# Mixture-of-experts stage: gates applied inside the experts, outputs added in DRAM, a shorter last stage

**Profile.** The page is one execution under the profiler, slowest core; times in us unless marked ns, Lnnn a source line. Parts: engine busy times, 40 slices in busy tenths (PEclk is TensorE's granted clock), DMA queues, the critical chain, the costliest instruction groups (busy, mean ns, idle before and its releaser), DMA issues. The chain is left out here.

```text
span 1374.5 us, 19434 instructions
## 1 busy us (share of the span) xinstructions
PE 1194.8 (87%) x6246; PEld 997.2 (73%) x6246; DVE 886.2 (64%) x1988; ACT 725.4 (53%) x1279; POOL 239.2 (17%) x293
## 2 busy tenths in 40 slices
PE   4687969759999999999999999999646999999960
PEld 2465656747877778787788788788536999999960
DVE  4535343578776567877566877755665777777747
ACT  3424343637667333767433566733324777777744
POOL 1110101000000000000000000000014656666623
PEclk9788888979999999999999999999757999999985
DMA  7201000000000000000000000060560111111144
GB/s 262 70 0 46 1 24 0 24 24 1 1 0 1 32 16 8 1 0 1 32 8 11 6 0 1 1 245 31 183 215 24 47 46 42 42 42 42 46 135 133
DMA packets 45481, 63.46 MB, mean 46 GB/s; under 512 B 7201, under 2 KB 35555, under 8 KB 45283
## 3 DMA queue, kind: packets, MB, share of 16 engines
q1 hardware_dynamic: 40244, 50.52, 11.2%
q0 software_dynamic: 4416, 12.06, 2.9%
q10 hardware_dynamic: 754, 0.03, 0.0%
HBM read 50.21 MB, written 12.39 MB: 46 GB/s over the span
## 5 line engine op out<-in xcount | busy, mean ns | idle before, releaser
L77 PE MATMUL x_psum<-x_s_lo,x_kq_hi 128*128 128x512 f32 (+1 forms) x312 | 126.0, 404 | 8.0 <-PEq L241 4.3
L77 PE MATMUL x_psum<-x_p_lo,x_v_hi 128*128 128x512 f32 (+1 forms) x312 | 124.4, 399 | 0.0
L78 PE MATMUL x_psum<-x_s_hi,x_kq_lo 128*128 128x512 f32 (+1 forms) x312 | 123.4, 396 | 0.0
L79 PE MATMUL x_psum<-x_p_hi,x_v_hi 128*128 128x512 f32 (+1 forms) x312 | 123.3, 395 | 0.0
L78 PE MATMUL x_psum<-x_p_hi,x_v_lo 128*128 128x512 f32 (+1 forms) x312 | 123.3, 395 | 0.0
L79 PE MATMUL x_psum<-x_s_hi,x_kq_hi 128*128 128x512 f32 (+1 forms) x312 | 123.2, 395 | 0.0
L1186 DVE CUSTOM_DVE_ANT_0 x_e<-x_psum,x_rsb,x_rs 128x512 f32<-128x512 f32 (+1 forms) x117 | 86.4, 747 | 48.9 <-PE x_psum L79 47.9
L1036 POOL TENSOR_TENSOR x_sq<-x_sq 128x512 f32<-128x512 f32 x12 | 15.5, 1291 | 578.4 <-ACT x_sq L1022 578.4
L77 PE MATMUL e_bank<-e_w_lo,e_g_hi 128*128 128x256 f32 x368 | 107.7, 293 | 0.1
L77 PE MATMUL e_bank<-e_xT_lo,e_w_hi 128*128 128x256 f32 x368 | 105.0, 285 | 2.3 <-DVE e_xT_lo L1915 1.4
L78 PE MATMUL e_bank<-e_xT_hi,e_w_lo 128*128 128x256 f32 x368 | 104.7, 284 | 0.0
(11 more groups left out here) (353 smaller groups left out, 3284.1 us busy)
## 6 DMA issues: line engine op xcount, KB each, us to landing
w<-in_w SPq DMA_DIRECT2D x16, 1024.0 KB, 12.5
w<-scratch_results SPq DMA_DIRECT2D x8, 512.0 KB, 7.8
x_rsb<-scratch_thin_inv SPq DMA_DIRECT2D x12, 256.0 KB, 3.9
x_rsb<-scratch_thin_rs SPq DMA_DIRECT2D x9, 256.0 KB, 3.9
h_x<-in_x SPq DMA_DIRECT2D x4, 512.0 KB, 6.0
sT<-in_xT SPq DMA_DIRECT2D x4, 512.0 KB, 7.2
h_w<-in_mlp_w SPq DMA_DIRECT2D x2, 1024.0 KB, 10.3
scratch_x<-h_x SPq DMA_DIRECT2D x4, 512.0 KB, 3.3
```

Of the source, the lines that this page charges most:

```text
L77: pe.matmul(out, w_hi, x_lo, start=start, stop=False)
L78: pe.matmul(out, w_lo, x_hi, start=False, stop=False)
L79: return pe.matmul(out, w_hi, x_hi, start=False, stop=stop)
```

**Old kernel.**

| | us |
|---|---|
| runs of the kernel: median (lowest, highest) | 1377.22 (1376.03, 1378.42) |
| the profiled execution, its own time | 1376.68 |
| its span in the profile | 1374.5 |
| from the end of routing's VectorE chain to TensorE's first work on an expert tile | 1037.85 to 1043.89 |
| one expert tile, in the loop | 12.1 |
| last output of the experts written by VectorE | 1327.88 |
| last stage: first load issued | 1333.72 |
| last ScalarE operation ends; its tiles are then stored | 1371.16 |

**Reference program.**

```
logits = x @ router_w + router_b + expert_bias
probs  = softmax(logits)                       # 8 experts
top_v, top_i = top_k(probs, 2);  top_v = top_v / (sum(top_v) + 1e-9)
gates[token, top_i] = top_v                    # zero elsewhere
out = sum over experts e of gates[:, e] * (gelu(x @ W1[e] + B1[e]) @ W2[e] + B2[e])
x   = layernorm(x + out)                       # no weights, eps 1e-5
```

**Change tried.** The experts stage now multiplies its outputs by the gates and adds them up in DRAM; the last stage only loads, norms and stores.

- A row of `x2` in DRAM gets two more values, the two gates of the token (258 values, 1032 B). They are stored with a third DMA of `route`, of 2048 pieces of 8 B. A second new DMA stores `x2` to a new tensor `totals` too.
- `route` leaves `which`, for each place, whether it is the token's first or second choice, and `row_of` now names the token's row, or a spare row for an empty place. Three DVE steps are new at its end; the two gate products are no longer steps of the chain.
- In `experts` the gather brings the gates. DVE picks the right one (`picked`, `weight`), multiplies the bias by it (`weighed`, once for each half), and multiplies and adds in the operation that empties PSUM. The scatter adds to `totals` (`compute_op=ALU.add`), and each tile's scatter waits for that of the tile before. `take` waits for `weight` too.
- SP loads `totals` (four DMAs of 512 KB) inside `experts`, when the last scatter has landed. The early load of `x2` is gone.
- `combine` is replaced by `last_norm`: factors for tiles 0 to 9 and then for 10 to 15; ACT applies them to tiles 0 to 12, DVE to 13 to 15; four stores.

The diff, cut to its core (semaphores, names and the arguments `earlier` of the calls of `give` are left out: the tile before the one given is waited for, in all tiles but the first):

```diff
@@ route @@
             for e in range(NE):
                 sp.dma_start(w2[:, e], io["w2"][e].rearrange("(c p) f -> p c f", p=P)).then_inc(ld_e, 16)
 
+            rows = io["x2"].rearrange("(t p) d -> p t d", p=P)
             sp.wait_ge(x2_ok, NT)
-            sp.dma_start(io["x2"].rearrange("(t p) d -> p t d", p=P), x2[:]).then_inc(kept, 16)
-            sp.wait_ge(kept, 16)
+            sp.dma_start(rows[:, :, 0:D], x2[:]).then_inc(kept, 16)
+            sp.dma_start(io["totals"][0:T].rearrange("(t p) d -> p t d", p=P), x2[:]).then_inc(kept, 16)
+            sp.wait_ge(gates_ok, TOP)
+            sp.dma_start(rows[:, :, D:], gate_rows[:]).then_inc(kept, 16)
+            sp.wait_ge(kept, 16 * 3)
...
-            pool.iota(spare_i[:], pattern=[[P, PLACES]], base=TOP * T + 1, channel_multiplier=1).then_inc(consts, 1)
+            pool.iota(spare_i[:], pattern=[[P, PLACES]], base=T + 1, channel_multiplier=1).then_inc(consts, 1)
...
             for i in range(TOP):
-                k.step(v.tensor_tensor(gate[:, i], gate[:, i], red[:], ALU.mult))
+                v.tensor_tensor(gate_rows[:, :, i], gate[:, i], red[:], ALU.mult).then_inc(gates_ok, 1)
...
             k.step(v.tensor_scalar(token_of[:], found_i[:], T - 1, None, ALU.bitwise_and))
-            k.step(v.tensor_tensor(row_of[:], found[:], empty[:], ALU.add))
+            k.step(v.tensor_scalar(which[:, :, 0], found[:], float(T), None, ALU.is_lt))
+            k.step(v.tensor_scalar(which[:, :, 1], found[:], float(T), None, ALU.is_ge))
+            k.step(v.scalar_tensor_tensor(out=folded[:], in0=which[:, :, 1], scalar=-float(T), in1=found[:], op0=ALU.mult, op1=ALU.add))
+            k.step(v.tensor_tensor(row_of[:], folded[:], empty[:], ALU.add))
@@ experts @@
+    W = D + TOP
...
-        xg = [room[:, i].rearrange("p (s d) -> p s d", s=SH) for i in range(2)]
+        flat = sT[:].rearrange("p c t -> p (c t)")
+        xg = [flat[:, (6 * CH + i * SH * W):(6 * CH + (i + 1) * SH * W)].rearrange("p (s d) -> p s d", s=SH) for i in range(1)]
+        xg.append(flat[:, 0:SH * W].rearrange("p (s d) -> p s d", s=SH))
...
+        picked, weight, weighed = sb("picked", [P, SH, TOP]), sb("weight", [P, 2, SH]), sb("weighed", [P, SH, D])
...
             sp.wait_ge(w1_hi_ok, TILES * FP)
             sp.wait_ge(w1_lo_ok, TILES * FP)
-            sp.dma_start(shared["rows_back"], io["x2"].rearrange("(t p) d -> p t d", p=P)).then_inc(shared["ld_back"], 16)
+            sp.wait_ge(y_out[0], 16 * SH * (TILES // 2 + 1))
+            sp.wait_ge(y_out[1], 16 * SH * (TILES // 2))
+            totals = io["totals"][0:T].rearrange("(t p) d -> p t d", p=P)
+            for c in range(NC):
+                sp.dma_start(shared["rows_back"][:, c * TPC:(c + 1) * TPC], totals[:, c * TPC:(c + 1) * TPC]).then_inc(shared["loaded"][c], 16)
...
                 if not first:
                     pool.wait_ge(xT_mm, i - 1)
+                    pool.wait_ge(weight_ok, i - 1)
...
-            def give(i, slot):
+            def give(i, slot, earlier=None):
                 pool.wait_ge(y_ok, SH * i + 1)
+                if earlier is not None:
+                    pool.wait_ge(y_out[1 - slot], 16 * SH * earlier)
...
-                    pool.indirect_dma_start(out=io["results"], out_offset=bass.IndirectOffsetOnAxis(rows[:, slot * SH + s:slot * SH + s + 1], 0),
-                                            in_=y[slot][:, s], in_offset=None).then_inc(y_out[slot], 16)
+                    pool.indirect_dma_start(out=io["totals"], out_offset=bass.IndirectOffsetOnAxis(rows[:, slot * SH + s:slot * SH + s + 1], 0),
+                                            in_=y[slot][:, s], in_offset=None, compute_op=ALU.add).then_inc(y_out[slot], 16)
...
                 v.tensor_tensor(xT_lo[:, slot].rearrange("p c n -> p (c n)"), bank[0][:],
                                 xT_hi[:, slot].bitcast(F32).rearrange("p c n -> p (c n)"), ALU.subtract).then_inc(xT_lo_ok, 1)
+                v.tensor_tensor(picked[:], xg[slot][:, :, D:], which[:, bass.ds(i * SH, SH)], ALU.mult).then_inc(picked_ok, 1)
+                v.wait_ge(picked_ok, i + 1)
+                v.tensor_reduce(weight[:, slot], picked[:], AX_X, ALU.add).then_inc(weight_ok, 1)
...
+                    v.wait_ge(weight_ok, i + 1)
+                    v.tensor_scalar(weighed[:, s], b2[:, bass.ds(ex * D, D)], weight[:, slot, s:s + 1], None, ALU.mult).then_inc(weighed_ok, 1)
+                    v.wait_ge(weighed_ok, i * SH + s + 1)
                     v.wait_ge(y_mm, i * SH + s + 1)
                     if s == 0 and not warm_up:
                         v.wait_ge(y_out[slot], 16 * SH * n)
-                    v.tensor_tensor(y[slot][:, s], bank[3 + s][:, 0:D], b2[:, bass.ds(ex * D, D)], ALU.add).then_inc(y_ok, 1)
+                    v.scalar_tensor_tensor(out=y[slot][:, s], in0=bank[3 + s][:, 0:D], scalar=weight[:, slot, s:s + 1],
+                                           in1=weighed[:, s], op0=ALU.mult, op1=ALU.add).then_inc(y_ok, 1)
@@ the last stage: combine goes, last_norm comes @@
+def last_norm(nc, io, shared):
+    x2, loaded = shared["rows_back"], shared["loaded"]
+    SPLIT = 10
+    GROUPS = [(0, 5), (5, 10), (10, 13), (13, 16)]
...
+        @block.sync
+        def _(sp):
+            out = io["out"].rearrange("(t p) d -> p t d", p=P)
+            for i, (a, b) in enumerate(GROUPS):
+                if i < 3:
+                    sp.wait_ge(out_act, b)
+                else:
+                    sp.wait_ge(out_dve, b - a)
+                sp.dma_start(out[:, a:b], x2[:, a:b]).then_inc(stored, 16)
+            sp.wait_ge(stored, 16 * len(GROUPS))
+
+        @block.scalar
+        def _(act):
+            for t in range(GROUPS[2][1]):
+                act.wait_ge(norm_ok, 1 if t < SPLIT else 2)
+                act.activation(x2[:, t], x2[:, t], ACT.Identity, bias=nb[:, t:t + 1], scale=rs[:, t:t + 1]).then_inc(out_act, 1)
+
+        @block.vector
+        def _(v):
+            k = Chain(v, vchain)
+            for first, end in ((0, SPLIT), (SPLIT, NT)):
+                sl = slice(first, end)
+                for t in range(first, end):
+                    if t == first or t % TPC == 0:
+                        v.wait_ge(loaded[t // TPC], BEFORE + 16)
+                    k.mark(v.bn_stats(stats[:, t], x2[:, t]))
+                v.wait_ge(vchain, k.base + k.n)
+                for t in range(first, end):
+                    k.mark(v.bn_aggr(mv[:, t], stats[:, t]))
+                v.wait_ge(vchain, k.base + k.n)
+                k.step(v.tensor_scalar(nb[:, sl], mv[:, sl, 1], EPS_LN, None, ALU.add))
+                rsqrt_steps(v, k, rs[:, sl], nb[:, sl], tmp[:, sl])
+                v.scalar_tensor_tensor(out=nb[:, sl], in0=mv[:, sl, 0], scalar=-1.0, in1=rs[:, sl], op0=ALU.mult,
+                                       op1=ALU.mult).then_inc(norm_ok, 1)
+            v.wait_ge(norm_ok, 2)
+            for t in range(GROUPS[3][0], NT):
+                v.tensor_scalar(x2[:, t], x2[:, t], rs[:, t:t + 1], nb[:, t:t + 1], ALU.mult, ALU.add).then_inc(out_dve, 1)
@@ kernel @@
-    for name, shape in (("x1", (T, D)), ("x2", (T, D)), ("results", (TOP * T + ROWS, D)),
+    for name, shape in (("x1", (T, D)), ("x2", (T, D + TOP)), ("totals", (T + ROWS, D)),
```

More of the change, by code:

```diff
@@ L1539, in route @@
         column_is = sb("column_is", [P, KT, PLACES], F32R)
-        found, empty = sb("found", [P, PLACES]), sb("empty", [P, PLACES])
+        gate, gate_rows = sb("gate", [P, TOP, NT]), sb("gate_rows", [P, NT, TOP])
+        found, empty, folded = sb("found", [P, PLACES]), sb("empty", [P, PLACES]), sb("folded", [P, PLACES])
         found_i = sb("found_i", [P, PLACES], I32)
@@ L1848, in _ @@
                     take(i + 2, slot)
-                    give(i - 1, 1 - slot)
+                    give(i - 1, 1 - slot, it)
             weights(TILES - 3)
             take(TILES - 1, 0)
-            give(TILES - 4, 1)
+            give(TILES - 4, 1, (TILES - 3) // 2)
             for i in range(TILES - 2, TILES):
                 weights(i)
-                give(i - 1, (i - 1) % 2)
-            give(TILES - 1, 0)
+                give(i - 1, (i - 1) % 2, i // 2)
+            give(TILES - 1, 0, TILES // 2)
             pool.wait_ge(y_out[0], 16 * SH * (TILES // 2 + 1))
@@ L2029, in _ @@
         @block.sync
         def _(sp):
-            for c in range(NC):
-                for k in range(TOP):
-                    results = io["results"][k * T:(k + 1) * T].rearrange("(t p) d -> p t d", p=P)
-                    sp.dma_start(yk[:, k, chunk(c)], results[:, chunk(c)]).then_inc(loaded[c], 16)
             out = io["out"].rearrange("(t p) d -> p t d", p=P)
-            for c in range(NC):
-                sp.wait_ge(out_ok, (c + 1) * TPC)
-                sp.dma_start(out[:, chunk(c)], x2[:, chunk(c)]).then_inc(stored, 16)
@@ L2039, in _ @@
-            sp.wait_ge(stored, 16 * NC)
+            for i, (a, b) in enumerate(GROUPS):
[5 more added lines that the diff above has]
```

(33 more changed lines are left out.)

22 lines of the change are left out of this document (9 added, 13 removed).

**Predicted.** TensorE was taken to bound the expert loop and a serial tail of waits the end. The tail's 19.2 us less 0.7 (routing) and 0.2 (first gather) gave 18.3 off 1376.68: 1358.4 us, own range 1356 to 1361.5.

**Effect.** The kernel now needs 1.2% less time.

The changed kernel took 1359.34 us (median of four runs, 1357.32 to 1360.82) against 1376.62 us of the kernel before (1374.14 to 1378.42): a ratio of 0.9875, 95% interval 0.9854 to 0.9895, 17 us less. A second group of runs gave 0.9861 (0.9846 to 0.9876). The forecast was 1358.4 us.

What follows compares the result with a forecast made beforehand.

Steps and rivals of the forecast that it cites:

- The tail: End stage, from the last output on: scatter, load, norm and store would end at 1355.3 us, saving 19.2 us.
- first group: End stage, VectorE: statistics, aggregates and chain for tiles 0 to 9 would give their factors at 1344.0 us.
- second group: End stage, VectorE: the remaining norm factors would take 2.1 + 0.6 + 2.6 us, until 1349.3.
- The price of the adding: Last scatter of the end: adding would lengthen its landing by 1.3 us, between nothing and 2.8.
- The meeting of the engines: End of the experts' block: SP's early loads take 2.6 us off the path, the meeting taking place beside the load.
- Routing: End of VectorE's routing chain: three more steps cost 0.7 us; the added stores cost nothing, by 4 us.
- The first gather: Start of the experts, where TensorE waits: rows of 1032 B instead of 1024 cost 0.2 us.
- rival 3: Routing: the gates' small pieces end the block, 1372 us at four times the time per piece, 1360 at twice; chance 0.04.
- VectorE in the loop: Expert loop: 1.0 us of added VectorE work per tile is covered by 1.3 us of waits, costing nothing.
- Rival 2: Expert loop: VectorE is late, its bias products held up by GpSimd; 9 us more, 1367 us; chance 0.15.
- GpSimd in the loop: Expert loop: adding scatters take 2.0 us each, 1.4 us more per tile against 2.0 of idle time, costing nothing.
- Rival 1: Expert loop: GpSimd becomes the bound through longer scatter issues; 1393 us at 3.2 us each; chance 0.13 slower, 0.06 partial.

Runs made afterwards that it cites:

- e1: Changed kernel with scatters that write instead of add, sums left out: 1356.0 us, ratio 0.9854.
- e2: Changed kernel with the four loads of the totals moved back behind the end of the experts' block: 1358.46 us, ratio 0.9872.
- e12: Second run of the changed kernel with the four totals loads behind the experts' block, beside the changed kernel itself: 1357.42 us, ratio 0.9863.
- e10: Kernel before with only the two result loads of the first chunk issued early, inside the experts' block: 1374.16 us, ratio 0.9976.
- e3: Kernel before with all eight result loads issued early by SP, inside the experts' block: 1376.07 us, ratio 1.000.
- e4: Changed kernel with four norm groups of four tiles instead of ten and six: 1362.05 us, ratio 0.9895.
- e5: Changed kernel with one more bias product on VectorE (128x256, result unused) per output half: 1369.69 us, ratio 0.9943.
- e8: Changed kernel without the weighting in the loop, the output operation adding the bare bias: 1357.94 us, ratio 0.9862.
- e7: Changed kernel with three more casts of 128x512 (result unused) on GpSimd per tile, ahead of the gather: 1391.59 us, ratio 1.0107.

**Why the prediction was right.**

**The tail.** Forecast: 27.8 us from the start of the last output to the end (1327.46 to 1355.3); measured 27.5. Term by term, in the trace above: scatter's issue to the loads' issue 3.8 against 4.04; first load 3.8 against 3.93; first group 7.7 against 7.27, since the chunks were there in time; second group 5.3 against 5.13 (1347.98 to 1353.11); ScalarE's 13 tiles 6.8 against 6.71; from there to the end 4.4 against 4.3. The price of the adding, 1.3 us between ends of 0 and 2.8, measured 1.5 (e1): GpSimd's last issue took 1.56 us instead of 0.97. The chain steps were all at 0.17, with GpSimd's sums gone.

**The meeting of the engines.** The 2.6 us that I took off measured 2.0 in the end stage (e2, e12), and nothing in the time; in the kernel before, with two loads early, it measured 2.4 in the end stage and 2.6 in the time (e10). The reason I gave was incomplete. I had the meeting beside the load and did not look at SP's own issuing, which ends in the same block; e3 shows that it can eat all of it. By a sum of this kind the kernel before would have gained 2.6 us from e3, and it gained nothing.

**Routing.** The first of the three new steps and the row behind them, and TensorE at the first gather:

```profile
1040.16 0.19 DVE L1713 TENSOR_SCALAR which<-r_found 128x46 f32<-128x46 f32 x1
...
1040.85 0.21 DVE L1716 TENSOR_TENSOR row_of<-r_folded,r_empty 128x46 int32<-128x46 f32 x1
...
1047.25 1.11 PE L2001 MATMUL e_bank<-ident,sT 128*128 128x128 f32 x4 [8.37 <-DMA sT<-scratch_x,e_tokens]
```

They cost 0.69 us (1040.16 to 1040.85), as forecast. Routing grew by 1.3; the other 0.6 is also in e10, a version of the kernel before (61.7 instead of 61.0), and missing in e4, so it isn't of the change. It is TensorE's clock. The stretch from 17.5 to 27.5 us behind the loads, in the kernel before and in the changed one:

```profile
994.13:1004.13 10.00, 6.13 (x51) 5.74 (x50) 8.65 (x45) 5.18 (x14) 0.00 (x0) 0.84 1.10 350
```

```profile
996.02:1006.02 10.00, 10.00 (x51) 9.96 (x51) 8.70 (x44) 5.04 (x13) 0.00 (x0) 0.50 1.09 347
```

The granted clock went up from the lower level (0.5) to the upper (1.0) at 18 us behind the loads before and stayed at the lower in the changed kernel; a transpose of the normed rows took 0.31 us there and 0.45 here. TensorE had been busy without a gap in the four us ahead of it in both. The clock went up as early in e3 and e4 alone (0.84 in both), and of the fourteen traces these three are the ones with a routing 0.6 us shorter than others of the same code. The first gather cost 0.15, forecast 0.2; the other traces of the changed loop have 6.30 to 6.42, those of the old one 6.25 to 6.29. The two added stores (us from issue to landing):

```profile
scratch_totals<-r_x SPq DMA_DIRECT2D x1, 2048.0 KB, 17.8
...
scratch_x<-r_gate_rows SPq DMA_DIRECT2D x1, 16.0 KB, 7.8
```

Issued at 1009.77 and 1020.99, they landed at 1027.6 and 1028.8. I had 1026 and 1034. The 2048 pieces of 8 B added 1.2 us behind 2 MB; the 6 us for them were an upper bound. The read-modify-write of the Trainium skill (DMA: Bandwidth & Descriptors, Specifications) does not show as a price here, and rival 3 is out by 12 us, as the block ended at 1041.

**VectorE in the loop.** I put 1.0 us of added work against 1.3 us of cover. The two kinds of wait that I counted, in the kernel before (1072 to 1312 us, 20 tiles):

```profile
DVE e_g_lo L1941 <- ACT e_g_hi L1890: 13.9, 21, 0.7
DVE sT L1952 <- PE e_bank L79: 13.5, 20, 0.7
```

So they were 1.4 us per tile, near my 1.3, and they are used up: in the changed kernel 0.6 us of them is left in all 20 tiles; the idle time ahead of the first low-half subtraction, 24.6 us in all, is the same in both traces. The work was mis-sized. The added instructions sum to 1.66 us: 0.4 for the two small steps with the gaps behind them, 1.14 for two bias products (0.57 on the mean, not 0.3), and 0.12 for the output operations (0.48 each, not 0.42). Instructions that follow closely overlap (one that starts at 1201.15 and takes 0.69 us is followed by the next at 1201.76), and the busy time with overlaps counted once grew by less, from 76.15 to 85.63 of 100 us, 1.2 us per tile. That is inside the cover, and e5 shows some 0.2 us left: the "nearly used up" of the forecast. So the outcome that I forecast for this stage held, though the price of a bias product was 0.57 us and not 0.3, and by less room than the sum had.

Rival 2 had a mechanism that is real, and a size that wasn't. One bias product of the two lies beside GpSimd's casts and takes 0.70 us instead of 0.35; what the Trainium skill says (SBUF — State Buffer, Who interferes with whom), that a `tensor_scalar` can take the ports that VectorE and GpSimd share and that the later instruction is blocked for the whole of the other, agrees with the trace for the casts. The other lies beside a scatter's issue and takes 0.35 to 0.54, and in e5 the added product beside the same scatter took 0.33, so no run here shows that issuing an indirect DMA holds VectorE up as a cast does. By my arithmetic of rival 2 each product would have lost 0.5 us and the kernel 9; they lost 0.2 on the mean, and e8 bounds the cost of the whole weighting at half a us or so.

**GpSimd in the loop.** 2.0 us forecast per scatter, 1.93 measured; some 0.6 us of idle time forecast, 1.08 measured, in part since the copies of the indices got shorter (per tile 0.61 to 0.40 us for the rows and 0.45 to 0.19 for the tokens, by GpSimd's groups from 1070 to 1312 us). Rival 1 needed 2.3 us. e7 shows that more work on GpSimd can make the kernel 1.1% slower than before, though in part by way of VectorE.

**Where the 19.5 us came from.** By experiment: the early loads 2.0 (e2), two chains fewer 3.6 (e4), less the price of adding, 1.5 (e1). The rest, 15.4, is what was left out, and no run tries it part by part; the two traces show where it lay. VectorE's first statistics and one of its three later groups of products, in the end stage before:

```profile
1343.54 1.40 DVE L1473 BATCH_NORM_STATS2 c_stats<-w 128x6 f32<-128x256 f32 x4
...
1348.27 1.67 DVE L2073 SCALAR_TENSOR_TENSOR w<-w,gate 128x256 f32<-128x256 f32 x4
```

From the first load's issue to the first statistics it was 9.8 us (from 1333.72) and is 3.9: ScalarE had to have two loads, and three engines' products and sums came first. That is 5.9 us. From the first statistics to the start behind the last factors it was 25.6 us (to 1369.09), and 17.4 in e4, which has four groups too: 8.2 us, of which 5.1 are VectorE's three groups of products and most of the rest the chain steps that took up to 0.65 us instead of 0.17 while GpSimd was adding. The last us or so lies ahead of the loads and behind the last factors (5.4 us before, 4.7 in e4).

**What to carry to other kernels.**

Work at the end of a kernel that only one engine does can be moved into a loop bound by another engine, as long as each moved instruction is priced with what it shares there; read the cover from every wait of the loop, count the added work as busy time with overlaps counted once, and measure what is left by adding work. An early DMA issue inside a block is worth its time only if the issuing engine gets through its own list before the first load lands. Compare two traces stage by stage, since an unchanged stage of 970 us moves by more than a small gain, and look at the granted clock of a stage before explaining half a us in it.

**What the runs showed that I had not expected.**

- Issuing eight loads of 512 KB took SP 7.29 us, four took 2.01 us: the first five issues of e3 took 0.36 to 0.57 us each, the last three 1.3 to 1.9, and the end of the block waits for them. That the queues were full by then is my reading; no run shows it.
- Scatters that add moved the same 12.1 MB in 8832 packets instead of 4416, and the DMA share in the loop went from 0.16 to 0.28 at 42 to 45 GB/s (e1).
- A `tensor_scalar` of 128x256 took 0.35 us alone, 0.35 to 0.54 beside a scatter's issue and 0.70 beside a cast on GpSimd, and with six casts in a row four of them took 3.9 us (e7).
- The granted clock of TensorE in one stretch of routing was 0.84 in some traces and 0.50 in others of the same code, which is worth 0.6 us.
- 2048 pieces of 8 B to DRAM landed 1.2 us behind a store of 2 MB.
